# A fused four-layer transformer block: VectorE's reading places, new turns, and rooms given up and doubled

### What is the reference?

```python
def full_layer(x, cond, context):                    # x (16, 256, 256), context (16, 120, 256)
    sh_a, sc_a, g_a, sh_m, sc_m, g_m = split(silu(cond) @ ada_w + ada_b, 6)
    h = ln(x) * (1 + sc_a) + sh_a
    x = x + g_a * (mha(h @ qkv_w + qkv_b) @ proj_w + proj_b)
    q = ln(x) @ q_w + q_b                            # layer 2: ln with gamma and beta
    k, v = split(context @ kv_w + kv_b, 2)           # layer 3: the context normalised first
    x = x + mha(q, k, v) @ cp_w + cp_b
    h = ln(x) * (1 + sc_m) + sh_m
    return x + g_m * (gelu(h @ fc1_w + fc1_b) @ fc2_w + fc2_b)
```

### Which lines change?

The words ending in `.d` are places in the order for VectorE, GpSimd and the DMA queue (the list `steps_d`): there they do their part of the steps Q, K, KV, V, PR, F20b and F21b. TensorE and ScalarE keep the word without `.d` (the list `steps`). The orders of the turns are new; the first turns (START) and the last ones (TAIL) are written out word by word, and the tables' products are cut into steps of their own (ZM0 to ZM3, ZG0, ZG1). One buffer instead of two: gate_now_P, and `gated`, which parts A and E now share. Two instead of three: k_G. Two instead of one: x_hat_R, x_t_R, context_t, v_self, o_t_B. The last addition of the MLP runs in two halves.

```diff
 TURN = """
-F.S0 f.PV3 f.O1 E.H0
-F.S1 E.H1 P.V P.RES
-F.S2 E.H2 P.LN
-F.S3 F.X E.H3 A.PR
-G.S0 F.M B.PR R.C E.RES
-G.S1 G.X E.F20a E.F20b R.N
-F.T0 G.M P.Q R.A R.RES e.N
-F.T1 F.PV0 P.K e.A
-G.T0 F.PV1 F.O0 R.LN e.LN p.N
-G.T1 G.PV0 G.O0 E.F21a p.A c.NC
-F.T2 G.PV1 G.O1 R.Q c.AC
-F.T3 F.PV2 R.KV E.F21b
-P.ld c.ld P.gld E.gld P.ST
+F.S0 E.RES f.O1 f.PV3 E.H0
+F.S1 P.V E.H1 P.V.d
+F.S2 P.LN E.H2
+F.S3 A.PR p.N E.H3 F.X P.gld A.PR.d
+G.S0 F.M B.PR B.PR.d R.C
+G.S1 E.F20a E.F20b R.N G.X
+F.T0 G.M R.A P.Q R.RES e.N
+F.T1 E.F20b.d P.K c.NC e.A P.Q.d F.PV0 P.K.d
+G.T0 P.ST p.A F.O0 e.LN R.LN F.PV1 G.O0
+G.T1 G.PV0 c.AC
+P.ld P.RES R.KV G.O1 R.KV.d E.F21a
+F.T2 R.Q G.PV1
+F.T3 c.ld E.gld E.F21b R.Q.d E.F21b.d F.PV2
 """.split()
 WITH_L1 = """
-F.S0 f.PV3 f.O1 E.H0
-F.S1 P.V P.LN P.RES
-F.S2 E.H1 E.H2
-F.S3 F.X E.H3 1R.LN 1R.RES
-1G.S0 F.M A.PR 1R.C E.RES
-1G.S1 1G.X B.PR E.F20a
-G.S0 1G.M E.F20b R.N
-G.S1 G.X E.F21a R.A R.RES e.N
-1G.T0 P.Q e.A
-1G.T1 1G.PV0 1G.O0 P.K
-F.T0 1G.PV1 1G.O1 E.F21b G.M p.N
-F.T1 F.PV0 1R.Q p.A
-G.T0 F.PV1 F.O0 1R.KV
-G.T1 G.PV0 G.O0 R.LN R.C 1B.PR 1p.NC 1p.N
-F.T2 G.PV1 G.O1 R.Q 1p.AC
-F.T3 F.PV2 e.LN R.KV 1p.A
-P.ld 1R.ld c.ld P.gld E.gld P.ST
+F.S0 f.PV3 E.H0
+F.S1 1R.C P.V P.V.d P.LN
+F.S2 P.gld E.H1 E.H2 f.O1
+F.S3 F.X 1R.LN E.RES E.H3
+1G.S0 A.PR F.M A.PR.d
+1G.S1 B.PR 1G.X E.F20a
+G.S0 1G.M B.PR.d E.F20b
+G.S1 1R.RES E.F21a
+1G.T0 E.F20b.d P.Q
+1G.T1 R.N e.N P.Q.d P.K G.X e.A 1G.O0 P.K.d 1G.PV0
+F.T0 E.F21b 1G.PV1
+F.T1 G.M R.A
+P.ld 1R.Q F.PV0 E.F21b.d
+G.T0 F.PV1 1G.O1 p.N p.A 1R.Q.d 1R.KV R.RES
+G.T1 R.LN R.C F.O0 G.PV0 1R.KV.d E.gld G.O0 1B.PR 1p.N
+F.T2 1p.NC G.PV1 R.Q 1B.PR.d
+F.T3 R.KV G.O1 1R.ld R.Q.d F.PV2 1p.A 1p.AC R.KV.d e.LN c.ld P.ST P.RES
+""".split()
+
+START = """
+P0.ld Z0.ZL P0.N P0.A P1.ld W0.load Z0.ZT Z0.ZC P0.LN Z0.ZM0 Z0.ZM1 Z0.ZM2 Z0.ZM3 W0.self P0.Q P0.Q.d P0.K
+P0.K.d P1.N P1.A Z0.ZG0 Z0.ZG1 Z0.ZS0 Z0.ZS1 Z1.ZL P2.ld R0.ld F0.S0 Z1.ZC Z1.ZM0 Z1.ZM1 Z1.ZM2 Z1.ZM3 Z2.ZL
+W0.cross F0.S1 P0.V P0.V.d F0.S2 P1.LN F0.S3 Z2.ZC Z2.ZM0 Z2.ZM1 Z2.ZM2 Z2.ZM3 Z2.ZG0 Z2.ZG1 Z2.ZS0 Z2.ZS1
+Z3.ZL F0.X P0.gld F0.M F0.T0 P1.Q P1.Q.d F0.T1 P0.RES F0.PV0 P1.K P1.K.d F0.PV1 F0.O0 P2.N P2.A R0.NC F0.T2
+R0.AC F0.T3 F0.PV2 P3.ld R1.ld F1.S0 Z3.ZC Z3.ZM0 Z3.ZM1 Z3.ZM2 Z3.ZM3 Z3.ZG0 Z3.ZG1 Z3.ZS0 Z3.ZS1 W1.load
+F0.PV3 F0.O1 F1.S1 P1.V P1.V.d F1.S2 P2.LN F1.S3 F1.X A0.PR A0.PR.d P1.gld F1.M R0.C R0.N F1.T0 P2.Q P2.Q.d
+R0.A R0.RES F1.T1 P1.RES F1.PV0 P2.K P2.K.d F1.PV1 F1.O0 R0.LN P3.N P3.A R1.NC F1.T2 R0.Q R0.Q.d R1.AC F1.T3
+F1.PV2 R0.KV R0.KV.d P4.ld R2.ld F2.S0 F1.PV3 F1.O1 F2.S1 P2.V P2.V.d F2.S2 P3.LN F2.S3 F2.X A1.PR A1.PR.d
+P2.gld G0.S0 F2.M R1.C G0.S1 G0.X R1.N F2.T0 G0.M P3.Q P3.Q.d R1.A R1.RES F2.T1 P2.RES F2.PV0 P3.K P3.K.d
+G0.T0 F2.PV1 F2.O0 R1.LN P4.N G0.T1 G0.PV0 G0.O0 P4.A R2.NC F2.T2 G0.PV1 G0.O1 R1.Q R1.Q.d R2.AC F2.T3 F2.PV2
+R1.KV R1.KV.d P5.ld R3.ld
+""".split()
+TAIL = """
+F14.PV3
+F15.S0 P15.gld E11.H0 P15.V F14.O1
+F15.S1 E11.H1
+F15.S2 E11.H2 P15.V.d
+F15.S3 A14.PR E11.H3 F15.X A14.PR.d F15.M
+G13.S0 B12.PR B12.PR.d
+G13.S1 G13.X E11.F20a E12.N
+F15.T0 E11.F20b G13.M R14.C R14.N E12.A
+F15.T1 F15.PV0 R14.LN
+G13.T0 R14.A E11.RES E11.F20b.d R15.NC F15.PV1 E12.LN F15.O0 E11.F21a
+G13.T1 G13.PV0 G13.O0 E11.F21b R15.AC
+F15.T2 R14.RES P15.RES G13.PV1 E12.gld R14.Q G13.O1 F15.PV2 R14.KV P11.ST E11.F21b.d
+F15.T3 E12.H0 R14.Q.d E12.H1 F15.PV3 R14.KV.d E12.H2 E12.H3 F15.O1
+G14.S0 A15.PR B13.PR A15.PR.d B13.PR.d R15.C E13.N
+G14.S1 G14.X E12.F20a E12.F20b E12.RES R15.N E12.F20b.d R15.A G14.M R15.RES
+G14.T0 R15.LN E13.A E13.LN R15.Q
+G14.T1 G14.O0 G14.PV0 R15.Q.d R15.KV G14.PV1 G14.O1 E12.F21a E13.H0 R15.KV.d E12.F21b E12.F21b.d E13.H2 E13.H1
+E13.RES E13.H3
+G15.S0 E13.gld B14.PR
+G15.S1 B14.PR.d E13.F20a E13.F20b G15.X G15.M E14.N
+G15.T0 E14.LN E14.A E13.F20b.d
+G15.T1 G15.PV0 E13.F21a G15.O0 G15.PV1 E14.H0 P12.ST G15.O1 E13.F21b E14.gld E14.H1 E14.H2 E13.F21b.d E14.H3
+B15.PR E15.gld E14.F20a E14.F20b B15.PR.d E15.N E14.RES P13.ST E14.F21a E14.F20b.d E15.LN E14.F21b E15.RES
+E15.A E15.H0 E15.H1 E15.H2 E15.H3 E15.F20a E15.F21a P14.ST E15.F20b E14.F21b.d E15.F20b.d E15.F21b P15.ST
+E15.F21b.d
 """.split()
 
 AHEAD = {"P": 1, "p": 2, "F": 0, "f": -1, "A": -1, "R": -1, "c": 0, "G": -2, "B": -3, "e": -3, "E": -4,
          "1p": -4, "1R": -5, "1G": -6, "1B": -6}
-
-WORD_AHEAD = {"P.ld": 3, "c.ld": 1, "1R.ld": -3, "P.gld": 1, "E.gld": -3, "P.V": 0, "P.RES": 0, "P.ST": -4}
+DIVIDED = ("Q", "K", "KV", "V", "PR", "F20b", "F21b")
+
+WORD_AHEAD = {"P.ld": 3, "c.ld": 1, "1R.ld": -3, "P.gld": 0, "E.gld": -3, "P.V": 0, "P.RES": 0, "P.ST": -4}
...
+    turns = [written_out(START, 0)] + [turn(i, nb) for i in range(3, 3 * nb - 1)] + [written_out(TAIL, LAYERS - 1)]
 
     orders = {3: (1, "cross")}
     for f, m in list(enumerate(FULL_LAYERS))[1:]:
         orders[f * nb - 1], orders[f * nb + 1] = (m, "self"), (m, "cross")
-    for i in range(2, len(FULL_LAYERS) * nb + 4):
-        turns.append(behind(turn(i, nb), "S1", [("W", *orders[i], 0)]) if i in orders else turn(i, nb))
+    for i, order in orders.items():
+        at = [step for r, m, step, n in turns[i - 2]].index("S1") + 1
+        turns[i - 2][at:at] = [("W", *order, 0)]
     steps = [e for now in turns for e in now]
     out, at = [], 0
     for r, m, step, n in steps:
...
+        elif step.endswith(".d"):
+            here = next(e[4] for e in reversed(out) if e[:4] == (r, m, step[:-2], n))
...
+    every = sequence(nb)
+
+    steps = [e for e in every if not e[2].endswith(".d")]
+    steps_d = [(r, m, step.removesuffix(".d"), n, here) for r, m, step, n, here in every if step not in DIVIDED]
+    for kinds in (("Q",), ("K", "KV"), ("V",), ("PR", "F20b", "F21b")):
+        assert [e for e in steps if e[2] in kinds] == [e for e in steps_d if e[2] in kinds], kinds
...
-        gate_now = {r: [sb(f"gate_now_{r}{i}", [P, 2, D]) for i in range(b)] for r, b in (("P", 2), ("E", 1))}
+        gate_now = {r: [sb(f"gate_now_{r}{i}", [P, 2, D]) for i in range(b)] for r, b in (("P", 1), ("E", 1))}
...
-        x_hat = {r: sb(f"x_hat_{r}", [P, t, D]) for r, t in tiles.items()}
-
-        rows, ordered_rows = (x_hat["C"][0:36, 0, i * P:(i + 1) * P] for i in range(2))
-        x_t = {r: sb(f"x_t_{r}", [P, KC, NT]) for r in "PRE"}
-        context_t = sb("context_t", [P, KC, S])
+        x_hat = {r: [sb(f"x_hat_{r}{i}", [P, t, D]) for i in range(2 if r == "R" else 1)] for r, t in tiles.items()}
+
+        rows, ordered_rows = (x_hat["C"][0][0:36, 0, i * P:(i + 1) * P] for i in range(2))
+        x_t = {r: [sb(f"x_t_{r}{i}", [P, KC, NT]) for i in range(2 if r == "R" else 1)] for r in "PRE"}
+        context_t = [sb(f"context_t{i}", [P, KC, S]) for i in range(2)]
...
-                 "G": [sb(f"k_G{i}", [P, 2, KC, 2, S]) for i in range(3)]}
+                 "G": [sb(f"k_G{i}", [P, 2, KC, 2, S]) for i in range(2)]}
 
         q_parts = sb("q_parts", [P, 2, KC, NT])
         k_parts = sb("k_parts", [P, 2, KC, NT])
-        v_one = {"F": [sb("v_self", [P, TT, H, HD + 1])], "G": [sb(f"v_ctx{i}", [P, H, HD + 1]) for i in range(3)]}
+        v_one = {"F": [sb(f"v_self{i}", [P, TT, H, HD + 1]) for i in range(2)], "G": [sb(f"v_ctx{i}", [P, H, HD + 1]) for i in range(3)]}
...
-        o_t = {r: sb(f"o_t_{r}", [P, KC, NT]) for r in "AB"}
+        o_t = {r: [sb(f"o_t_{r}{i}", [P, KC, NT]) for i in range(2 if r == "B" else 1)] for r in "AB"}
...
-        gated = {r: sb(f"gated_{r}", [P, TT, D]) for r in "AE"}
-
-        cond, cond_e = (gated["A"][0:nb, t, :] for t in range(2))
+        gated = sb("gated", [P, TT, D])
+
...
-                elif step == "F21b":
-                    pool.wait_ge(gated_ready[r].sem, gated_ready[r].after(m, n))
+                elif step in ("F20b", "F21b"):
+                    t = int(step[2])
+                    pool.wait_ge(gated_ready[r].sem, gated_ready[r].after(m, n, t))
                     pool.wait_ge(x_biased["E"].sem, x_biased["E"].after(m, n))
-                    nc.gpsimd.tensor_tensor(x[n][:, :, :], x[n][:, :, :], gated[r][:, :, :], ALU.add)\
+                    nc.gpsimd.tensor_tensor(x[n][:, t, :], x[n][:, t, :], gated[:, t, :], ALU.add)\
                         .then_inc(x_out_ready.sem, 1)
...
+            def gated_added(r, m, n):
+
+                at = gated_jobs.index((r, m, n))
+                if at > 0:
+                    er, em, en = gated_jobs[at - 1]
+                    added = x_mid_ready if er == "A" else x_out_ready
+                    dve.wait_ge(added.sem, added.after(em, en))
...
-            for r, m, step, n, here in steps:
+            for r, m, step, n, here in steps_d:
...
-                elif step == "ZG":
-                    for g, at in enumerate((2 * D, 5 * D)):
-                        for k in range(KC):
-                            last = mm(ps[0:nb, g * D:(g + 1) * D], silu_t[:, k, :], w_ada[:, k, at:at + D],
-                                      start=k == 0, stop=k == KC - 1)
+                elif step in ("ZG0", "ZG1"):
```

(102 more changed lines are left out.)

68 lines of the change are left out of this document (35 added, 33 removed).

### What does the profiler show before the change?

One profiled execution on the slowest core, in us unless ns is written; L12 is line 12 of the kernel. 1 busy time (PEld: TensorE's weight loads), 2 busy tenths in 40 slices (PEclk: granted clock), 3 DMA queues, 4 the chain that ended last, 5 costly groups with the idle time before them and its releaser, 6 DMA issues.

```text
span 2659.9 us, 66182 instructions
## 1 busy us (share of the span) xinstructions
PE 2510.3 (94%) x27522; PEld 1877.3 (71%) x27522; DVE 1825.8 (69%) x3543; ACT 1268.4 (48%) x1810; POOL 452.7 (17%) x461
## 2 busy tenths in 40 slices
PE   6778999999999999999999999999999999999998
PEld 5556677667777777767677777777777777777766
DVE  3466677777777777777666677777777777777752
ACT  0324554444454445545454545455454544545443
POOL 0011111112111111111111111121212112111111
PEclk7889999999999999999999999999999999999999
DMA  5322222222222222222221212222222221222201
GB/s 185 99 80 69 82 73 79 77 82 76 71 71 68 81 71 83 78 92 89 66 75 50 85 64 74 75 75 89 66 97 88 78 83 61 86 67 78 83 28 40
DMA packets 236652, 207.55 MB, mean 78 GB/s; under 512 B 87634, under 2 KB 221972, under 8 KB 236356
## 3 DMA queue, kind: packets, MB, share of 16 engines
q1 hardware_dynamic: 236356, 203.32, 23.5%
HBM read 58.34 MB, written 4.39 MB: 24 GB/s over the span
## 4 chain that ended last, share of the span: by engine, by line
PE 80%; DVE 11%; issue 4%; ACT 3%; SPq 1%; DMA 1%; POOL 0%; POOLq 0%; DVEq 0%; ACTq 0%
PE ring L1238 11%; PE o_acc L1216 11%; PE ring L1125 10%; PE ring L1247 9%; PE score L1163 8%; PE score L1185 8%; PE ring L1228 7%; PE ring L1024 5%; DVE row_max_F L861 4%; PE score L1190 3%; PE ring L1144 2%; ACT probs L997 2%; PE ring L1147 2%; PE ring L1133 2%; DVE row_max_G L861 2%
## 5 line engine op out<-in xcount | busy, mean ns | idle before, releaser
L997 ACT ACTIVATE probs<-score 120x2048 f32<-120x2048 f32 (+1 forms) x320 | 601.4, 1879 | 364.3 <-PE score L1190 353.5
L861 DVE TENSOR_REDUCE row_max_F<-score 128x8 f32<-128x2048 f32 x192 | 437.9, 2281 | 82.1 <-PE score L1163 82.1
L1238 PE MATMUL ring<-x_t_E,w_fc 128*128 128x256 f32 x1536 | 374.7, 390 | 0.5 <-DVE gated_E L915 0.5
L1247 PE MATMUL ring<-w_fc,h_t 128*128 128x256 f32 x1536 | 369.3, 387 | 1.0 <-ACT h_t L1008 1.0
L1008 ACT ACTIVATE h_t<-ring,cols 128x256 f32<-128x256 f32 x384 | 160.9, 470 | 370.2 <-PE ring L1238 370.2
L861 DVE TENSOR_REDUCE row_max_G<-score 128x16 f32<-128x1920 f32 x128 | 276.0, 2157 | 89.4 <-PE score L1163 89.3
L1238 PEld LDWEIGHTS ring<-x_t_E,w_fc 128*128 128x128 f32 x1536 | 279.1, 190 | 66.3 <-issue 18.6
L1247 PEld LDWEIGHTS ring<-w_fc,h_t 128*128 128x128 f32 x1536 | 284.3, 191 | 58.2 <-issue 19.2
L744 DVE SCALAR_TENSOR_TENSOR q_parts<-ring,cols,q_parts 128x256 fp32r<-128x256 f32 x224 | 97.4, 476 | 183.9 <-ACT q_parts L979 183.7
L1216 PE MATMUL o_acc<-probs,v_self 128*17 128x256 f32 x3072 | 205.0, 384 | 0.0
L1163 PE MATMUL score<-k_F,q_F 32*128 32x256 f32 x3072 | 145.7, 306 | 57.9 <-DVE row_max_F L861 48.3
(11 more groups left out here) (134 smaller groups left out, 3807.9 us busy)
## 6 DMA issues: line engine op xcount, KB each, us to landing
q_G<-q_parts SPq DMA_DIRECT2D x256, 128.0 KB, 2.1
q_F<-q_parts SPq DMA_DIRECT2D x192, 128.0 KB, 2.1
k_F<-k_parts SPq DMA_DIRECT2D x96, 256.0 KB, 2.5
k_F<-k_parts SPq DMA_DIRECT2D x192, 128.0 KB, 2.2
k_G<-k_parts SPq DMA_DIRECT2D x128, 120.0 KB, 2.1
k_G<-k_parts SPq DMA_DIRECT2D x256, 60.0 KB, 1.9
gate_now_P<-gate_rows SPq DMA_DIRECT2D x48, 256.0 KB, 3.6
gate_now_E<-gate_rows SPq DMA_DIRECT2D x48, 256.0 KB, 3.8
```

The source lines that it names most:

```text
L861: nc.vector.tensor_reduce(dst, src, AX.X, ALU.max).then_inc(row_max_ready[r].sem, 1)
L997: nc.scalar.activation(probs[v % 2][0:keys, :, :], score[0:keys, :].rearrange("p (h q) -> p h q", h=2 * GROUPS), ACT.Exp, scale=SCALE).the ...
L1238: last = mm(ps[:, c % 2 * NT:(c % 2 + 1) * NT], w_fc1[:, k, c * P:(c + 1) * P], x_t[r][:, k, :], start=k == 0, stop=k == KC - 1)
L1247: last = mm(ps[:, 0:D], h_t[:, k, t * P:(t + 1) * P], w_fc2[:, k, :], start=k == 0, stop=k == MC - 1)
```

### How long did it take before?

| | before |
|---|---|
| median of 3 runs | 2662.85 us (2662.66 to 2663.58) |
| profiled execution's own time | 2661.72 us |
| its span | 2659.9 us |
| TensorE busy | 2510.3 us (94%) |
| VectorE busy | 1825.8 us (69%) |
| ScalarE busy | 1268.4 us (48%) |
| GpSimd busy | 452.7 us (17%) |

### Did it help?

The kernel now needs 2.2% less time.

The changed kernel takes 2602.89 us (2600.05 to 2605.52, 4 runs) against 2663.05 us for the kernel before on the same chip: ratio 0.9775, 95% interval 0.9762 to 0.9787, so 60.2 us less. Its profiled execution spans 2601.0 us; TensorE is busy 2504.6 us of it (96%), VectorE 1859.6 us (71%).

The account below looks back on a forecast made before the run. TensorE was taken to bound the kernel, with 149.7 us idle in the whole trace. From 2662.9 us, minus 33 (layer 1 turns), 30 (start) and 8 (tail), plus 5 (late turns), gives 2597 us, range 2560 to 2638 us.

Parts of the forecast that it names:

- the turns with layer 1: 1200 us stretch with the cross-attention-only layer's turns: reading places and more TensorE work take some 33 of 55.6 us idle.
- the late turns: Saturated turns: may pay 5 us for the single gate room and single product room that two kernel parts now share.
- the tail: Last 160 us: packed closer, it gives back 8 of 18.5 us of TensorE idle time.
- the start: First 300 us: table products between the first score units, split over ring buffers, bring back 30 of 72.1 us idle.
- VectorE's queue and not its rate: 1200 us stretch: short waits, 29.6 us for self-attention maxima and 8.8 us for last products, come from VectorE's in-order work.
- a reading whose product isn't there yet: 1200 us stretch: VectorE works in order, so such a reading holds up the maximum behind it; 29.6 us in 34 waits.
- reading places and more TensorE work between score units: 1200 us stretch: the two means expected to take some 33 of the 55.6 us of TensorE idle time.
- The strongest way to the other side: Late .d readings and shared rooms cost two 1 us waits in each of 44 turns: 2680 us; slower by over 0.2%, 0.09.

### Why was the prediction right, and which of its terms were wrong?

**The total.** 2597 us were forecast and 2602.9 us measured, because errors in the terms cancelled: the turns with layer 1 gave 14 us more than forecast, the late turns and the tail 10.6 us more, and the start 31.7 us less. That the sum came so near is luck. The main cause of the 60 us is the order of the nineteen turns that carry layer 1, in which VectorE's late steps no longer stand ahead of the score maxima that TensorE waits for: with these turns alone put back into their old order the kernel took 2649.9 us, 47.0 us more, and the waits for these maxima were back at 29.6 us.

**The turns with layer 1: mechanism right in the main, size too small.** The forecast said that TensorE's many short waits there are VectorE's queue and not its rate, and gave 33 us. It measured 47.0 us. Over the same nineteen turns VectorE is busy 836 of 1163 us before and 861 of 1116 us after, so its rate was not the limit; TensorE's idle time there fell from 77.7 to 32.8 us, and from 300 to 1500 us its waits for the self-attention maxima went from 29.6 to 0.9 us. That VectorE keeps to its order is what a trace shows: with each reading put right behind its product, it stood 2.63 us at a reading whose product wasn't there, while a step behind it was ready. By the Trainium skill, "Perfetto Trace Analysis", section "Tensor Engine Instruction (MATMUL, LD_WEIGHTS)", VectorE's and ScalarE's queues are strict first in, first out; for VectorE this trace agrees, with its 2.63 us. The forecast named one thing that holds up a maximum, a reading whose product isn't there yet. The trace before shows two in each turn: behind such a reading a norm came late and the first maximum with it (TensorE waited 0.92 us), and ahead of the second maximum stood the turning of value products, which were there already (0.91 us).

**How the gain is made up: the step was put too simply.** The forecast named reading places and more TensorE work between score units as if each added its share, and left out that turnings and norms moved too. Moved without the reading places, these lose. With the changed order but the readings closed up behind their products the kernel took 2731.6 us, with 91.1 us of waits for turned value products. With the kernel before and only the turnings and norms moved it took 2685.8 us, 22.7 us more than before, though the waits for the maxima fell to 7.7 us. Both together, with TensorE's old order, gave 2620.4 us: 29.5 us of the 47.0. TensorE's new order, on top of them, gave the other 17.5 us. The nineteen turns by themselves say the same: 1162.7 us before, 1186.9 with only the turnings and norms moved, 1133.4 with the reading places too, 1115.6 with TensorE's order as well. Reading places with all else in the old order were not tried.

**The start: the term that failed.** The forecast took 30 us out of 72.1 us idle in the first 300 us, since table products would stand between the first score units. Counted to the same event, the first maximum of turn 3, the start became 1.7 us longer (179.3 to 181.0 us). Up to 180 us TensorE's waits are, before and then after:

```profile
PE score L1163 <- DVE row_max_F L861: 9.7, 5, 2.3
PE ring L1024 <- DVE x_hat_C L776: 9.4, 4, 2.6
PE score L1163 <- DMA k_F<-k_parts: 8.7, 2, 6.4
PE ring L1024 <- DVE gated_A L717: 6.8, 1, 6.8
```

```profile
PE score L1244 <- DVE row_max_F L937: 9.7, 6, 2.3
PE ring L1101 <- DVE x_hat_C L853: 8.8, 4, 2.6
PE score L1244 <- DMA k_F<-k_parts: 7.6, 2, 5.9
PE ring L1101 <- DVE gated L785: 6.8, 1, 6.8
```

They are the same four waits, and only 9.7 of the 18.7 us of waits for maxima in the first 300 us belong to the start at all. The old order already had the tables behind the first score units, so cutting them finer opened no gap that was closed before; I read the rest, the waits for the table rows and for the keys' transfer, as chains of the first image with too little else ready. TensorE's idle time up to the event went from 49.1 to 48.3 us, and its busy time for the same 1174 matmuls from 130.2 to 132.7 us, at a mean granted clock of 0.80 and then 0.79: nothing was filled that the time would show. The 8.9 us of idle time that fell in the first 300 us belonged to the turns from 3 on. No run tried the start by itself, but it repeats: 179.1 and 179.3 us in the two kernels with the old start, 179.6 to 181.8 us in the five with the new one.

**The late turns: a loss of 5 us was forecast and 2.4 us were gained.** The 25 turns after layer 1 take 46.74 us each before and 46.64 us after. TensorE was busy 996.5 of 1000 us there, so there was little to win, and the single gate room and the shared product room cost nothing that can be seen. The doubled rooms gave nothing either: with five of them single again the kernel took 2601.8 us.

**The tail: near.** 8 us were forecast and 11.2 us came from the first maximum of turn 47 to the end. TensorE's waits for the MLP's norm fell from 6.9 us to 1.6 us, and its mean granted clock over that part rose from 0.95 to 0.98. No run tried the tail by itself either; the two kernels with the old one took 149.0 and 149.5 us for this part, the five with the new one 138.3 to 140.1 us.

**The strongest way to the other side** was that readings placed late would hold a ring buffer or the scores in each turn, for 2680 us. The changed kernel shows no such wait. That case counted 44 turns as having no waits now, though nineteen of them are the ones with layer 1, which had most of them. The danger was real but lay the other way round: readings placed too early hold the turnings, and that cost 129 us when it was tried.

### What carries over to other kernels?

When engines walk one list in order, give a consumer's step its own place in the list, behind work of that engine that is ready, and move the steps and the places together: here the moved turnings and norms without reading places cost 23 us over the kernel before with TensorE's old order and 68 us with its new one, and the two together gained 29.5 us. Look for the gain in the stretch where the bounding engine has many short waits; a start that waits on one image's chain isn't filled by cutting its side work finer. Compare the same event in two traces, not the same microsecond, before a gain is put down to a stretch.

### What did the runs show of the hardware that was not expected?

Waits can cost more than their own time. With each reading put right behind its product in the changed order, eight turns (from turn 8 to 16) took 547.0 us against 484.2 us in the changed kernel. Of these 62.8 us, TensorE's added idle time is 44.8 us (52.2 less 7.4); the other 18.0 us is busy time for the same work. The self-attention's value products, half of them right behind such waits, took 459 ns on average where the changed kernel has 382 ns. The windows around one wait of 2.38 us, which ends at 1085.12 us, show it by the granted clock (PEclk, third from the end of each line):

```profile
core 0: us, PE busy (x) PEld busy (x) DVE busy (x) ACT busy (x) POOL busy (x), PEclk, DMA share, GB/s
1084.00:1085.00 1.00, 0.00 (x0) 0.00 (x0) 0.97 (x3) 0.00 (x0) 0.00 (x0) 1.00 0.50 162
1085.00:1086.00 1.00, 0.88 (x16) 0.42 (x16) 0.92 (x3) 0.00 (x0) 0.00 (x0) 0.87 0.72 211
1086.00:1088.00 2.00, 2.00 (x19) 1.26 (x16) 1.15 (x4) 0.43 (x1) 0.00 (x0) 0.50 0.31 80
1088.00:1090.00 2.00, 2.00 (x33) 0.98 (x26) 1.19 (x1) 1.87 (x3) 0.00 (x0) 0.71 0.46 123
```

Right behind the idle time the clock falls to 0.50, the 1.2 GHz of its two levels, while TensorE works on. Not every wait did this: of the sixteen waits of 2.38 to 2.56 us in the eight turns, eleven were followed by a granted clock of 0.50 and five by 1.00. With only the turnings and norms moved in the kernel before, where the value products waited 41.5 us in 33 waits and only one reached 2.4 us, the mean clock from 300 to 1500 us was 1.00; even so, TensorE's busy time for the same 12510 matmuls of the nineteen turns rose from 1085.0 to 1095.2 us. The Trainium skill, "TensorE: Matmul & The Clock Gate", section "HAM oscillation — how this bites in real kernels", tells of a matmul kernel whose repeated waits for data bring TensorE back to half clock each time; here eleven of sixteen such waits of about 2.4 us did.
